# Moving 140 of 392 record scatters out of a sort and into the two phases behind it

## The edit

In the second sort GpSimd scatters only 18 of the 28 record groups (252 of 392 scatters), spread over the 28 steps, with all the message scatters. Two groups (28 scatters) are issued in the phase of the keys by source, and eight (112 scatters) in the first sum, on GpSimd, which did nothing in both. For this the positions by destination and the records stay in SBUF until the first sum has ended. The number of scatters, their form and their data are the same. `sum_pass` loses an unused branch (a table gathered by an index).

```diff
@@ -38,6 +38,8 @@
 FIRST = {-2: -2, -1: -1, 0: 0, 1: 2, 2: 4, 3: 6, 4: 8, 5: 10, 6: 12, 7: 13, 8: 14}
 MT = 4
 NU = CO // UN
+REC_SORT = 18
+REC_FS = 20
 NBR = NP // (P * TR)
 assert NP >= N and HI * LO == NP and CO % UN == 0
 
@@ -355,11 +357,11 @@
                     hb = [sb(f"m_hb{u}", [P, T, 2 * D], F32, c) for u in range(2)]
                     ht = sb("m_ht", [P, 2, T * P], F32, c)
                     rr = [sb(f"m_rr{u}", [P, T, D + 2], F32, c) for u in range(2)]
-                    rec, attr, wght = sb("rec", [P, CO, 5], F32, c), sb("rec_attr", [P, CO, 2], F32, c), sb("rec_weight", [P, CO], F32, c)
+                    attr, wght = sb("rec_attr", [P, CO, 2], F32, c), sb("rec_weight", [P, CO], F32, c)
                     pT = ps("m_pT", [P, MT * P], F32, c)
                     pU = ps("m_pU", [P, 8, D], F32, c)
                     m_in = sem2("m_inputs")
-                    m_sc, r_sc = sem2("m_scattered", keep=True), kept("records_scattered")
+                    m_sc = sem2("m_scattered", keep=True)
                     m_T, m_ev, m_mm, m_r = sem("m_transposed"), sem("m_copied"), sem("m_multiplied"), sem("m_rows_ready")
                     r_in, r_rec = sem("record_inputs"), sem("records_ready")
                 else:
@@ -430,21 +432,19 @@
                                     out=r_rows[:, :], out_offset=bass.IndirectOffsetOnAxis(ap=pos_src[:, m * T + t:m * T + t + 1], axis=0),
                                     in_=rr[m % 2][:, t, :], in_offset=None).then_inc(m_sc[m % 2], 16)
 
-                        def put_records(j):
-                            pool.wait_ge(s_pos, j + 1)
-                            for n in range(j * UN, (j + 1) * UN):
-                                pool.indirect_dma_start(
-                                    out=rec_d[:, :], out_offset=bass.IndirectOffsetOnAxis(ap=pos_i[:, n:n + 1], axis=0),
-                                    in_=rec[:, n, :], in_offset=None).then_inc(r_sc, 16)
                         for m in range(NU):
                             put_messages(m)
                         pool.wait_ge(r_rec, 1)
+                        done = 0
                         for j in range(NU):
-                            put_records(j)
+                            if (j + 1) * REC_SORT // NU > done:
+                                pool.wait_ge(s_pos, done + 1)
+                                put_records(pool, [done])
+                                done += 1
                             put_messages(NU + j)
                         for u in range(2):
                             pool.wait_ge(m_sc[u], T * 16 * NU)
-                        pool.wait_ge(r_sc, 16 * CO)
+                        pool.wait_ge(r_sc, 16 * UN * REC_SORT)
 
                     @block.vector
                     def _(dve):
@@ -724,6 +724,15 @@
                         steps(pe, two_steps, NU // 2)
             end_phase()
 
+        def put_records(pool, groups):
+
+            for n in (j * UN + k for j in groups for k in range(UN)):
+                pool.indirect_dma_start(
+                    out=rec_d[:, :], out_offset=bass.IndirectOffsetOnAxis(ap=pos_dst[:, n:n + 1], axis=0),
+                    in_=rec[:, n, :], in_offset=None).then_inc(r_sc, 16)
+        held = ExitStack()
+        pos_dst, rec = sb("pos_dst", [P, CO], I32, held), sb("rec", [P, CO, 5], F32, held)
+        r_sc = kept("records_scattered")
         with ExitStack() as c:
             ones = sb("ones", [P, LO], F32, c)
             zero16 = sb("zero16", [P, P], F16, c)
@@ -737,7 +746,7 @@
                     o.did(nc.vector.memset(before[:, 0:(G - 1) * P], 1.0))
                     o.did(nc.vector.tensor_copy(before[:, (G - 1) * P:], below[:, :]))
                     o.restart()
-            src_i, dst_i, pos_src, pos_dst = [sb(nm, [P, CO], I32, c) for nm in ("src_i", "dst_i", "pos_src", "pos_dst")]
+            src_i, dst_i, pos_src = [sb(nm, [P, CO], I32, c) for nm in ("src_i", "dst_i", "pos_src")]
             sort_by("bysrc", src_i, pos_src, last_s, None, cnt_s)
             sort_by("bydst", dst_i, pos_dst, last_d, last_d_f, None, messages=True)
 
@@ -814,6 +823,11 @@
                     for dst, src in stores:
                         sp.dma_start(flat(dst), src[:, :]).then_inc(s_w, 16)
                     sp.wait_ge(s_w, 16 * len(stores))
+
+                @block.gpsimd
+                def _(pool):
+                    put_records(pool, range(REC_SORT, REC_FS))
+                    pool.wait_ge(r_sc, 16 * UN * REC_FS)
 
                 @block.vector
                 def _(dve):
...
@@ -963,13 +977,12 @@
                 ge(pe, s_am, b - 3)
                 nc.tensor.transpose(pR[b % 4], keyr[b % 2][:, :], ident[:, :]).then_inc(s_tr, 1)
 
-        def sum_pass(name, table, index):
-
-            W = D if index is not None else D + 2
+        def sum_pass(name, table):
...
@@ -1011,13 +1020,10 @@
                         for u in range(2):
                             sp.wait_ge(s_st[u], 16 * NBR // 2)
 
-                    if index is not None:
-                        @block.gpsimd
-                        def _(pool):
-                            pool.wait_ge(s_ix, 16)
-                            for b in range(NBR):
-                                ge(pool, s_msg, b - 1)
-                                gather(pool, table, ix[:, b * TR:(b + 1) * TR], g[b % 2], s_g[b % 2])
+                    @block.gpsimd
+                    def _(pool):
+                        put_records(pool, range(REC_FS, NU))
+                        pool.wait_ge(r_sc, 16 * CO)
 
                     @block.tensor
                     def _(pe):
...
@@ -2007,7 +2013,8 @@
                         o.restart()
             end_phase()
 
-        sum_pass("sum0", r_rows[0:NP, :], None)
+        sum_pass("sum0", r_rows[0:NP, :])
+        held.close()
         tables_by_destination()
         node_pass("net0", sum_s[:, :], blocks(last_s, TN),
                   [("hb", lambda b: blocks(A["x"], TN)[b], slice(0, D)), ("cnt", lambda b: blocks(cnt_s, TN)[b], None),
```

More of the change, by code:

```diff
@@ L964, in turn_keys @@
                 nc.tensor.transpose(pR[b % 4], keyr[b % 2][:, :], ident[:, :]).then_inc(s_tr, 1)
-        def sum_pass(name, table, index):
-            W = D if index is not None else D + 2
+        def sum_pass(name, table):
+            W = D + 2
             with ExitStack() as c:
@@ L971, in two @@
                     return [sb(f"{name}_{nm}{u}", shape, dt, c) for u in range(2)]
-                ix = sb(f"{name}_ix", [P, CO], I32, c)
                 kt, sd, hd = [sb(f"{name}_{nm}", [P, NBR, TR], F32, c) for nm in ("key", "same", "head")]
@@ L982, in sum_pass @@
                 pR = [fx[q % 2].rearrange("p (q a) f -> p q (a f)", a=2)[:, 4 * (q // 2), :] for q in range(4)]
-                s_ld, s_ix, s_kr, s_tr, s_am = [sem(f"{name}_{x}") for x in ("loaded", "index", "key_spread", "key_rows", "matrices")]
-                s_g, s_st = sem2(f"{name}_gathered", keep=True), sem2(f"{name}_stored")
+                s_ld, s_kr, s_tr, s_am = [sem(f"{name}_{x}") for x in ("loaded", "key_spread", "key_rows", "matrices")]
+                s_g, s_st = sem2(f"{name}_rows_loaded"), sem2(f"{name}_stored")
                 s_msg, s_fl, s_scan, s_car, s_tmp, s_fix = [sem(f"{name}_{x}") for x in (
@@ L987, in sum_pass @@
                 wide = "(b p t) -> p b t"
-                per = 16 if index is None else 16 * TR
                 def by_t(tile):
@@ L997, in load @@
                             sp.dma_start(g[b % 2][:, :, :], blocks(table, TR)[b]).then_inc(s_g[b % 2], 16)
-                        if index is not None:
-                            sp.dma_start(ix.rearrange("p (b t) -> p b t", t=TR), index.rearrange(wide, p=P, t=TR)).then_inc(s_ix, 16)
                         for tile, src in ((kt, key_sh[1, 1:NP + 1]), (sd, same_s)):
                             sp.dma_start(tile[:, :, :], src.rearrange(wide, p=P, t=TR)).then_inc(s_ld, 16)
-                        if index is None:
-                            load(0)
-                            load(1)
+                        load(0)
+                        load(1)
                         for b in range(NBR):
-                            if index is None and b + 2 < NBR:
+                            if b + 2 < NBR:
                                 sp.wait_ge(s_msg, b + 1)
@@ L1039, in _ @@
                             u = b % 2
-                            act.wait_ge(s_g[u], per * (b // 2 + 1))
+                            act.wait_ge(s_g[u], 16 * (b // 2 + 1))
                             ge(act, s_scan, b - 1)
```

## The program it belongs to

```python
def _layer0(x, src, dst, edge_attr, ...):       # segment sum by source
    msg = jnp.concatenate([x[dst], edge_attr], axis=1)
    msg = jnp.maximum(msg @ W1a + b1a, 0.0) @ W1b + b1b
    summed = jax.ops.segment_sum(msg, src, num_segments=N)
    counts = jax.ops.segment_sum(ones, src, num_segments=N)
    agg = summed / jnp.maximum(counts, 1.0)[:, None]
    return jnp.maximum(jnp.concatenate([x, agg], 1) @ W2a + b2a, 0.0) @ W2b + b2b
def _layer1(x, src, dst, pseudo, W, ...):       # two spline convolutions
    ...
    agg = jax.ops.segment_max(msg, dst, num_segments=N)   # needs edges by destination
def _layer2(X, edge_vals, ...):                 # 10 rounds of a weighted sum by destination
def _layer3(x, src, dst):                       # weighted sum by source
```

## Where the time went without the edit

| | |
|---|---|
| time, median of 3 | 12052.57 us (12051.91 to 12059.8) |
| profiled execution, time | 12053.59 us |
| profiled execution, span | 12051.7 us |
| busy: VectorE (DVE) / GpSimd (POOL) | 65% / 64% of the span |
| busy: TensorE (PE) / ScalarE (ACT) | 39% / 22% of the span |
| indirect scatters and gathers, line L436 (records) | 392 in the second sort |
| indirect scatters, line L429 (messages) | 392 in the second sort, 386.4 us busy |

### Profiler output for the unedited kernel

One profiled execution on the slowest core, in us unless ns is written; L12 is line 12 of the kernel. 1 busy time (PEld: TensorE's weight loads), 2 busy tenths in 40 slices (PEclk: granted clock), 3 DMA queues, 4 the chain that ended last, 5 costly groups with the idle time before them and its releaser, 6 DMA issues. The chain is left out here.

```text
span 12051.7 us, 102675 instructions
## 1 busy us (share of the span) xinstructions
PE 4687.5 (39%) x20741; PEld 3092.3 (26%) x20741; DVE 7889.2 (65%) x18080; ACT 2695.3 (22%) x6163; POOL 7717.0 (64%) x8043
## 2 busy tenths in 40 slices
PE   7988851979997788771000000000000000000000
PEld 2445431865556555571000000000000000000000
DVE  8876646557773577687676767667666676655548
ACT  1433322222222222232111111111111111111331
POOL 6537760757772477506676767667676676767665
PEclk9988875559997899895555555555555555555555
DMA  3211124441114311262222222222222222333223
GB/s 93 86 47 43 27 21 119 91 88 27 26 26 100 70 25 25 48 168 60 49 52 49 52 49 52 47 49 52 49 52 49 49 51 53 78 89 104 68 82 121
DMA packets 913987, 748.41 MB, mean 62 GB/s; under 512 B 683659, under 2 KB 686860, under 8 KB 913612
## 3 DMA queue, kind: packets, MB, share of 16 engines
q1 hardware_dynamic: 652844, 486.95, 14.2%
q0 software_dynamic: 257152, 259.02, 12.8%
q10 hardware_dynamic: 3744, 0.19, 0.0%
HBM read 391.39 MB, written 354.17 MB: 62 GB/s over the span
## 5 line engine op out<-in xcount | busy, mean ns | idle before, releaser
L315 POOL DMA_INDIRECT round_g<-h_tab,round_ix x3920 | 3698.7, 944 | 1890.2 <-issue 1708.7
L2131 PE MATMUL round_pC<-round_sc,round_A 128*128 128x64 f32 x560 | 184.7, 426 | 4844.3 <-DVE round_sc L2203 4844.3
L1840 PE MATMUL conv_pU<-spl,conv_zT 128*128 128x320 f32 (+2 forms) x4704 | 1541.1, 457 | 52.1 <-DVE conv_cmb L1960 49.4
L2131 PEld LDWEIGHTS round_pC<-round_sc,round_A 128*128 128x128 f32 x560 | 140.2, 311 | 4888.9 <-issue 4888.9
L2200 DVE TENSOR_TENSOR round_msg<-round_g,round_pW 128x896 f32<-128x896 f32 x280 | 471.1, 1682 | 1055.4 <-DMA round_g<-h_tab,round_ix 1055.4
L1840 PEld LDWEIGHTS conv_pU<-spl,conv_zT 128*128 128x128 f32 (+2 forms) x4704 | 827.2, 196 | 463.3 <-issue 246.5
L1797 POOL DMA_INDIRECT mx_n<-conv_rows,conv_nx x784 | 766.6, 978 | 265.2 <-issue 237.4
L2145 ACT ACTIVATE round_pF<-round_same 128x896 f32<-128x896 f32 x281 | 259.1, 922 | 1848.0 <-DVE round_sc L2203 1836.4
L1790 POOL DMA_INDIRECT conv_g<-y_rows,conv_ix x392 | 393.3, 1003 | 407.8 <-DMA conv_ix<-src_d 267.4
L1884 ACT ACTIVATE conv_zT<-conv_pZ 128x256 f32<-128x256 f32 x784 | 299.2, 382 | 1449.7 <-PE conv_pZ L1830 1449.4
L429 POOL DMA_INDIRECT r_rows<-m_rr,pos_src x392 | 386.4, 986 | 333.9 <-ACT m_rr L595 213.6
(11 more groups left out here) (375 smaller groups left out, 14156.7 us busy)
## 6 DMA issues: line engine op xcount, KB each, us to landing
h_tab<-round_rows SPq DMA_DIRECT2D x280, 448.0 KB, 2.6
round_g<-h_tab,round_ix POOLq DMA_INDIRECT x3920, 2.6
mx_n<-bysrc_empty SPq DMA_DIRECT2D x56, 448.0 KB
n_conv_ga<-mx_n SPq DMA_DIRECT2D x56, 448.0 KB, 3.6
pair_sums<-sum_rows SPq DMA_DIRECT2D x28, 896.0 KB
sum_g<-r_rows SPq DMA_DIRECT2D x28, 462.0 KB, 3.9
x_rows<-n_net_o SPq DMA_DIRECT2D x28, 455.0 KB, 3.5
xd_rows<-bysrc_gx SPq DMA_DIRECT2D x28, 448.0 KB
```

Of the source, the lines that this page charges most:

```text
L315: pool.indirect_dma_start(out=dst[:, t, :], out_offset=None, in_=table, in_offset=bass.IndirectOffsetOnAxis(ap=idx[:, t:t + 1], axis=0)).t ...
L1840: x = t_.matmul(pU[par].rearrange("p j o -> p (j o)"), zT[par][0:w, k, :], splw[0:w, k, :], start=(k == 0), stop=(k == 2))
```

## Expected

The prediction took GpSimd to bound the second sort's position half, and TensorE, VectorE and ScalarE after the change, at 22.6 us a step; 12052.6 - 124 saved + 8 for shared DMA engines = 11937 us, range 11912 to 11968 us.

## Measured

The edit saved 1.2% of the run time.

The kernel with the change takes 11911.56 us (median of 4 runs, 11902.75 to 11919.26), beside 12056.18 us for the kernel before (median of 4 runs in all). The ratio is 0.988, with a 95% interval of 0.9866 to 0.9895: faster by 1.2%. The two traces differ by nearly the same, 12051.7 - 11905.6 = 146.1 us of span.

The account below looks back on a forecast made before the run.

Parts of the forecast that it names:

- What was won: Second sort's position half: GpSimd sets the pace at 26.7 us a step; after the change 20.3 us, no longer the slowest.
- The step without the wait: Position half of the second sort: a step takes 26.7 - 4.1 = 22.6 us, set by TensorE, VectorE and ScalarE together.
- a step of 24 us: Position half: the step without the stall may take 24 us, part of ScalarE's wait lying beside other work; kernel 11975 us.
- The end of the sort: After the last position at about 1632: message written 3.5 us later, 7 scatters take 9 us, then 11.7 us to keys' load.
- some 124: Second sort: last message scatter starts at about 1644 and not 1770.6, saving some 124 us.
- The scatters in the two later phases: Keys' phase and first sum: the 140 moved scatters fit, costing 3 us and 5 us through shared DMA engines.
- strongest way to a slower kernel: Keys' phase and sum: scatters delay small loads and row loads, phases grow by over 130 us, kernel about 12070 us.

## Looking back

### Why the direction was right and the range was missed

The forecast was 11937 us, with a range of 11912 to 11968 us; 11911.56 us were measured. The gain was 144.6 us and not 116. The time lies only 0.4 us below the range, and single runs lie on both sides of that bound (11902.75 to 11919.26), so the edge itself says little. The 29 us of gain that were not forecast do.

**What was won: right.** It was said that GpSimd sets the pace of the second sort's position half (21 scatters of 1.27 us are 26.7 us a step), that ScalarE's waits for message buffers follow from this, and that with a third of the record scatters moved the other engines set the pace. This is the main cause: the 27 steps of the half took 695.0 us and now take 576.6 us, ScalarE's waits (89.3 us between 1100 and 1700 us) are gone, and the last message scatter starts at 1614.4 and not at 1770.6 us. With 22 record groups instead of 18 in the sort that scatter started at 1653.9 us, waits returned, and of the 1.2% only 0.8% were left (ratio 0.9917 to the kernel before). With 16 groups nothing more was won (0.9874, beside the change's 0.988). With all 28 groups in the sort and only their order changed, messages ahead of records, the time was that of the kernel before (ratio 0.9998).

**The step without the wait: this is the step that failed.** It was estimated as 26.7 - 4.1 = 22.6 us, which puts the last position at 1632 us. It is 21.4 us, and the last position came at 1595.6. Of these 36 us 33 are the steps, and 3 are a start of the half at 1019.0 and not at about 1022. Taking the wait off a step that waits leaves work done at a reduced clock. With the wait TensorE was idle for 5.0 us of each step and its granted clock was 0.89 of the 2.4 GHz (a mixture of stretches at 2.4 and at 1.2 GHz, the latter behind the gap), and the work of a step kept it busy for 21.8 us (478.6 us in 22 steps). Without the wait the clock is 0.98 and the same work takes 20.0 us a step. With extra matmuls put into the gap of the kernel before, its clock rose to 0.96 and the work beside the wait fell from 22.6 to 21.7 us a step, with all scatters in place. That is 0.9 of the 1.2 us; the rest stays open. The Trainium skill (TensorE: Matmul & The Clock Gate, "Part 1: The HAM clock gate") says that the throttled clock is the default and activity releases it; the trace agrees, 0.89 with the gaps and 0.98 without. The kernel before could have told the number: its first five steps, ahead of the first wait, took 107.0 us, 21.4 each, at a clock of 0.97. The forecast also named a step of 24 us, on the ground that part of the wait lay beside other work (11975 us); the step went the other way.

**The end of the sort: smaller misses.** The last message scatter was put 12.5 us behind the last position. It was 18.8 us, as GpSimd was still issuing a record group (it ended that group 11 us after the last position). From there to the load of the keys 11.7 us were taken over unchanged. It was 8.6, since GpSimd's drain at the barrier behind the sort took 3.5 us and not 6.9. And the forecast's own times give 126 us of gain where it says some 124. Together the sort ended 159.3 us earlier and not 124.

**The scatters in the two later phases: the place was right, the price was too small and its reason mostly wrong.** The 140 scatters fit: they need 36 and 142 us in phases of 57 and 205 us. They were given 8 us for shared DMA engines and cost 14.0 us. The load of the keys landed after 31.7 us with them and without. Only 2.6 us are a slower sum: from its first message block to its last it took 171.4 us without scatters, 172.8 with 56 and 174.0 with 112; what slows it was not tested. The other 11.4 us are GpSimd's drain at the barriers: 2.33 us after the 28 scatters of the keys' phase and 9.19 us after the 112 of the sum, where it took 0.05 us without scatters. With a drain issued on GpSimd ahead of each barrier, beside the other engines' work, the two phases took 250.6 and not 261.7 us (the kernel's time, 0.9862 of the kernel before beside 0.988, moved only within its intervals). A slowdown of over 130 us in these phases, named as the strongest way to a slower kernel, did not come.

The two misses, 35.3 us too little gain in the sort and 6 us too little given back, make up the 29 us.

### What to carry to other kernels

Moving work off an engine that sets the pace is worth its excess over the next slowest engine and no more; count the next one's step where it runs without a wait, often at the start of the stage, and don't subtract the wait from a step that waits. The gaps on TensorE lowered its clock here, so closing them gave more than their length (5.3 us a step for a wait of 4.1). When GpSimd's scatters go into another phase's shadow, let its drain lie there too.

### What the runs showed of the hardware

- A scatter of 128 rows occupies GpSimd for 0.97 us and about 0.30 us of issue, whether a row has 264 bytes (messages) or 20 (records). The Trainium skill (DMA: Bandwidth & Descriptors, "SWDGE vs HWDGE vs iDMA") says that DMAs issued from GpSimd have their descriptors written by software on it; the equal times agree with a price that does not depend on the bytes. The number of rows was 128 in every scatter, so a price per row is not shown.
- GpSimd's drain at a barrier was 0.05 us in a phase without scatters, 2.33 us after 28, 4.6 after 56 (22 groups in the sort) and 9.19 after 112, about 0.082 us each, though all had landed. Beyond that the count doesn't tell it: after 140 (16 groups in the sort) it was 2.25 us, and at the end of the sort it was 6.9 us with 588 scatters in the position half (6.3 with messages ahead of records), 3.5 with 504 or 448, and 6.9 again with 420. What sets it stays open.
- TensorE's granted clock was 0.50 to 0.58 in the 2 us that began 1.5 us after each of ScalarE's waits for a message buffer in the kernel before, and in the step shown it was back at 1.00 some 6 us later. The same four matmuls took 2.98 us behind a gap and 1.58 at 1.00.
- Scatters beside VectorE's work did not slow it: its 128x896 additions in the sum took 1.69 us before and 1.68 us after (medians).
